# The start of the head-pair loop: scan rows and pair 1's weights loaded one block earlier, pair 0's rotary swap and duplication done by engines

**Trace summary.** One profiled execution on the slowest core, in us unless ns is written; L12 is line 12 of the kernel. 1 busy time (PEld: TensorE's weight loads), 2 busy tenths in 40 slices (PEclk: granted clock), 3 DMA queues, 4 the chain that ended last, 5 costly groups with the idle time before them and its releaser, 6 DMA issues. The chain is left out here.

```text
span 742.4 us, 8247 instructions; the slowest of 8 cores (725.2 to 742.4 us)
## 1 busy us (share of the span) xinstructions
PE 601.2 (81%) x2618; PEld 446.1 (60%) x2618; DVE 540.0 (73%) x814; ACT 392.4 (53%) x704; POOL 393.1 (53%) x362
## 2 busy tenths in 40 slices
PE   1868897779569899769637698999999999999555
PEld 0657663247458687548425586767677777777322
DVE  3586568437999999965455488888888888876365
ACT  3455552767533535224523657576767676766122
POOL 2153553006847474313355678778787878765100
PEclk9988999869979999888777899999999999999959
DMA  8621540356936373313241553534343433310070
GB/s 242 226 65 40 181 145 11 96 143 178 284 99 180 107 197 102 105 24 98 19 114 36 87 119 48 106 53 106 55 104 56 103 59 54 53 41 0 0 234 28
DMA packets 33770, 74.15 MB, mean 100 GB/s; under 512 B 5776, under 2 KB 11152, under 8 KB 33088
## 3 DMA queue, kind: packets, MB, share of 16 engines
q1 hardware_dynamic: 33728, 73.63, 39.7%
HBM read 62.41 MB, written 4.92 MB: 91 GB/s over the span
## 5 line engine op out<-in xcount | busy, mean ns | idle before, releaser
L1789 DVE TENSOR_TENSOR_SCAN scan_state<-scan_da,scan_state 128x512 f32<-128x512 f32 x64 | 105.3, 1645 | 12.9 <-POOL scan_state L1615 11.8
L1615 POOL TENSOR_TENSOR scan_state<-scan_u,scan_rows_b 128x512 f32<-128x512 f32 x64 | 99.3, 1551 | 13.8 <-DMA scan_rows_c<-bc_dram 13.8
L1626 POOL TENSOR_TENSOR scan_state<-scan_state,scan_rows_c 128x256 f32<-128x256 f32 x64 | 53.8, 841 | 68.8 <-DVE scan_state L1789 68.8
L1771 DVE TENSOR_REDUCE pair_nmax<-pair_s 128x1 f32<-128x512 f32 x64 | 43.8, 684 | 41.1 <-PE pair_s L1883 40.9
L112 POOL TENSOR_TENSOR ffn_wgu<-down_raw,ffn_wgu 128x1024 fp32r<-128x1024 f32 x14 | 37.2, 2655 | 63.6 <-ACT ffn_wgu L984 63.6
L1907 PE MATMUL pair_o<-pair_pt,pair_v 128*128 128x256 f32 x256 | 63.0, 390 | 4.4 <-DVE X L1784 2.4
L1907 PEld LDWEIGHTS pair_o<-pair_pt,pair_v 128*128 128x128 f32 x256 | 49.2, 194 | 14.6 <-issue 7.1
L1709 ACT COPY pair_pt<-pair_t 128x512 f32<-128x512 f32 x64 | 37.4, 585 | 34.2 <-PE pair_t L1924 34.2
L1628 POOL TENSOR_TENSOR scan_y<-scan_y,scan_state 128x256 f32<-128x256 f32 x64 | 52.0, 813 | 5.0
L1891 PE MATMUL pair_o<-pair_wo,pair_ot 128*128 128x512 f32 x112 | 52.6, 592 | 0.0
L1681 ACT ACTIVATE pair_probs<-pair_s,pair_nmax 128x512 f32<-128x512 f32 x64 | 44.0, 688 | 8.1 <-DVE pair_nmax L1771 8.0
(11 more groups left out here) (342 smaller groups left out, 1799.9 us busy)
## 6 DMA issues: line engine op xcount, KB each, us to landing
ternary_abs<-in_ffn_w SPq DMA_DIRECT2D x24, 352.0 KB, 3.7
ternary_raw<-in_ffn_w SPq DMA_DIRECT2D x24, 352.0 KB, 4.9
down_raw<-in_ffn_w SPq DMA_DIRECT2D x16, 512.0 KB, 6.7
pair_raw_q<-in_pair_w SPq DMA_DIRECT2D x8, 576.0 KB, 4.1
wq_dram<-ternary_quant SPq DMA_DIRECT2D x24, 176.0 KB, 3.2
wq<-wq_dram SPq DMA_DIRECT2D x3, 1408.0 KB, 12.8
ffn_draw<-in_ffn_w SPq DMA_DIRECT2D x16, 256.0 KB, 4.8
pair_wo<-in_pair_w SPq DMA_DIRECT2D x8, 512.0 KB, 6.3
```

Source lines behind the costliest of these rows:

```text
L1615: pool.tensor_tensor(st[:, m % 3], g.u[:, ct], rows_b[:, n % NROW], ALU.mult).then_inc(s["dbu"], 1)
L1626: pool.tensor_tensor(own, own, rows_c[:, n % NROW], ALU.mult).then_inc(s["z"], 1)
L1771: dve.tensor_reduce(nmax[:, q:q + 1], sc[q % 2][:], AX_X, ALU.max, negate=True).then_inc(s["nmax"], 1)
L1789: dve.tensor_tensor_scan(st[:, n % 3], da[:, n % 2], st[:, n % 3], 0.0, ALU.mult, ALU.add).then_inc(s["scan"], 1)
```

**Old kernel.**

| | before |
|---|---|
| median of 2 runs (lowest to highest) | 745.91 us (742.96 to 748.87) |
| the profiled execution | 744.21 us, span 742.4 us on core 1 |
| the other cores' spans | 725.2 to 740.9 us |
| the second block starts | at 363.97 us of the span |
| PE busy 366 to 390 us | 11.45 of 24 us, mean granted clock 0.71 |
| PE busy 500 to 550 us | 48.04 of 50 us, mean granted clock 1.00 |

**Reference program.**

```python
# attention: 16 heads (8 pairs), DN=128 plain + DR=64 rotary
q = (cq @ Wq_up.T + bq_up)                       # cq: 384 latents
q_rope = _rope(q[..., DN:], cos, sin)            # x1*cos - x2*sin, x1*sin + x2*cos
kvu = (c_kv @ Wkv_up.T + bkv_up)                 # k_nope, v
scores = (q_full @ k_full) / sqrt(DN + DR)
out = softmax(scores) @ v @ Wo.T
# scan: 16 states, 4 blocks of 128 channels on a core = 64 steps of 128x512
state = state * exp(d * A) + (d * u) * b
y += state * c
```

**Change tried.** Rows of `scan_rows` 0 to 2 and pair 1's `q` and `kv` weights are loaded by the first block's queue, behind its constants. For pair 0 alone, the half swap is made by four VectorE products of 32 partitions each that read the other quarter (with a subtraction, as the sign of the table is the other quarter's), and the duplication by four ScalarE copies of 64 partitions. Scans 0 and 1 come ahead of VectorE's first fill. ScalarE and GpSimd split pair 1's `q` weights at the start of the second block, `kv` a little later. Row 2 is no longer loaded in the loop, and pair 2's loads no longer stand behind pair 0's rotary DMAs.

```diff
 # latent_down, sync
+                for n in range(NROW):
+                    load_rows(sp, g, n)
+                for piece in ("q", "kv"):
+                    pair_load(sp, g, piece, 1)
 # latent_heads, sync
-                load_rows(0)
-                load_rows(1)
-                for piece in ("q", "kv"):
-                    pair_load(sp, g, piece, 1)
-                rotary(0)
                 for piece in ("q", "kv"):
                     pair_load(sp, g, piece, 2)
                 for r in range(PAIRS):
                     if r + 1 < PAIRS:
-                        load_rows(2 * r + 2)
+                        if r:
+                            load_rows(sp, g, 2 * r + 2)
                         rotary(r + 1)
 # gpsimd
                 dbu(0)
-                for m in range(AHEAD):
+                dbu(1)
+                for k in range(KQ):
+                    pair_lo(pool, g, "q", 1, k)
+                emit(0)
+                step(1)
+                pair_lo(pool, g, "kv", 1, 0)
+                for m in range(2, AHEAD):
                     step(m)
-                for piece in ("q", "kv"):
-                    for k in range(W1_CHUNKS[piece]):
-                        pair_lo(pool, g, piece, 1, k)
 # scalar
+                def rotary0_of(u):
+                    for k in range(2):
+                        act.copy(qr1[k * DR:(k + 1) * DR, 0, u], rot[u * DR:(u + 1) * DR]).then_inc(s["qr_dup0"], 1)
+
                 decay(0)
-                decay(1)
-                for n, f in enumerate(FIRST):
-                    fill(f)
-                    if n == 3:
-                        rotary(0)
-                    if n == 4:
-                        decay(2)
                 for k in range(KQ):
                     pair_hi(act, g, "q", 1, k)
+                decay(1)
+                for f in FIRST[:4]:
+                    fill(f)
+                rotary(0)
+                rotary0_of(0)
+                fill(FIRST[4])
+                rotary0_of(1)
+                decay(2)
+                pair_hi(act, g, "kv", 1, 0)
                 decay(3)
-                pair_hi(act, g, "kv", 1, 0)
 # vector
+                def rotate_turned0(k):
+                    dve.tensor_tensor(swapped[quarter(k)], qr[quarter(k ^ 1)], rope[quarter(k ^ 1), 1], ALU.mult).then_inc(s["rot2"], 1)
+                def rotate_sum0():
+                    dve.wait_ge(s["rot1"], 1)
+                    dve.wait_ge(s["rot2"], 4)
+                    dve.tensor_tensor(rot[:], rot[:], swapped[:], ALU.subtract).then_inc(s["rot"], 1)
+                scan(0)
+                scan(1)
                 rotate_a(0)
-                for n, f in enumerate(FIRST):
-                    fill(f)
-                    if n == 0:
-                        scan(0)
-                    if n == 3:
-                        rotate_b(0)
-                        scan(1)
-                    if n == 4:
-                        rotate_lo(0)
-                        scan(2)
+                fill(FIRST[1])
+                for k in range(4):
+                    rotate_turned0(k)
+                fill(FIRST[2])
+                rotate_sum0()
+                fill(FIRST[3])
+                rotate_lo(0)
+                scan(2)
+                fill(FIRST[4])
```

More of the change, by code:

```diff
@@ L64 @@
 W1_CHUNKS = {"q": KQ, "kv": 1}
+NROW = 3
 SCALE1 = float((DN + DR) ** -0.5)
@@ L1443, in pair_load, with load_rows @@
     sp.dma_start(g.raw[piece][:], g.dram["pair_w"][r, :, at:at + size]).then_inc(g.s[f"{piece}_load"], 16)
+def load_rows(sp, g, n):
+    if n >= NROW:
+        sp.wait_ge(g.s["dbu"], CT * (n - NROW + 1))
+        sp.wait_ge(g.s["z"], CT * (n - NROW + 1))
+    loaded = g.s[f"rows{n % NROW}"]
+    sp.dma_start(g.rows_b[:, n % NROW], g.bc_dram[n:n + 1].to_broadcast([P, NT])).then_inc(loaded, 16)
+    sp.dma_start(g.rows_c[:, n % NROW], g.bc_dram[NS + n:NS + n + 1, HALF:].to_broadcast([P, HALF])).then_inc(loaded, 16)
 def pair_load_o(sp, g, r):
@@ L1499, in latent_heads @@
         AHEAD, NSTEP = CT, CT * NS
-        NROW = 3
-        rows_b, rows_c = sb("scan_rows_b", [P, NROW, NT]), sb("scan_rows_c", [P, NROW, HALF])
+        rows_b, rows_c = g.rows_b, g.rows_c
         da = sb("scan_da", [P, 2, NT])
@@ L1541, in latent_heads @@
         slot = lambda r, u: 2 if u else r % 2
+        quarter = lambda k: slice(k * (DR // 2), (k + 1) * (DR // 2))
         norm_sem = (s["norm_dve"], s["norm_act"])
@@ L1565, in _ @@
             def _(sp):
[L1566 to L1571, removed]
                 def rotary(r):
@@ L1575, in rotary @@
                     sp.wait_ge(s["qr_in"], r + 1)
-                    if r:
-                        sp.wait_ge(s["rot"], r)
+                    sp.wait_ge(s["rot"], r)
                     for k in range(2 * U):
@@ L1597, in _ @@
                     if r + 1 < PAIRS:
-                        load_rows(2 * r + 2)
+                        if r:
+                            load_rows(sp, g, 2 * r + 2)
                         rotary(r + 1)
-                        load_rows(2 * r + 3)
+                        load_rows(sp, g, 2 * r + 3)
                     if r + 3 < PAIRS:
@@ L1620, in step, with emit @@
                 def step(m):
-                    n, ct = m // CT, m % CT
                     if m + 1 < NSTEP:
                         dbu(m + 1)
+                    emit(m)
+                def emit(m):
+                    n, ct = m // CT, m % CT
                     own = st[:, m % 3, HALF:]
@@ L1649, in rotary @@
                     act.wait_ge(s["rot"], r + 1)
+                    if r > 1:
+                        act.wait_ge(s["qr_dup"], DUP * (r - 1))
                     if r:
-                        act.wait_ge(s["qr_dup"], DUP * r)
                         act.wait_ge(s["qr_lo"], r)
@@ L1658, in fill @@
                     if kind == "qr":
+                        if r == 1:
+                            act.wait_ge(s["rot2"], 4)
+                        if r > 1:
+                            act.wait_ge(s["qr_swap"], SWAP * (r - 1))
                         if r:
-                            act.wait_ge(s["qr_swap"], SWAP * r)
                             act.wait_ge(s["rot1"], r)
@@ L1741, in rotate_a @@
                     dve.wait_ge(s["qr_in"], r + 1)
+                    if r == 1:
+                        dve.wait_ge(s["qr_dup0"], 2 * U)
                     if r:
@@ L1745, in rotate_a @@
                     dve.tensor_tensor(rot[:], qr[:], rope[:, 0], ALU.mult).then_inc(s["rot1"], 1)
+                def rotate_turned0(k):
[4 more added lines that the diff above has]
+                    dve.tensor_tensor(rot[:], rot[:], swapped[:], ALU.subtract).then_inc(s["rot"], 1)
                 def rotate_b(r):
-                    dve.wait_ge(s["qr_swap"], SWAP * (r + 1))
+                    dve.wait_ge(s["qr_swap"], SWAP * r)
                     dve.tensor_tensor(swapped[:], swapped[:], rope[:, 1], ALU.mult).then_inc(s["rot2"], 1)
                     dve.wait_ge(s["rot1"], r + 1)
-                    dve.wait_ge(s["rot2"], r + 1)
+                    dve.wait_ge(s["rot2"], r + 4)
                     dve.tensor_tensor(rot[:], rot[:], swapped[:], ALU.add).then_inc(s["rot"], 1)
@@ L1874, in scores @@
                         pe.wait_ge(s["f_lo"], low_place["qn", u, r] + 1)
-                        pe.wait_ge(s["qr_dup"], DUP * (r + 1))
+                        if r:
+                            pe.wait_ge(s["qr_dup"], DUP * r)
+                        else:
+                            pe.wait_ge(s["qr_dup0"], 2 * (u + 1))
                         pe.wait_ge(s["qr_lo"], r + 1)
@@ L1956, in stage_latent1 @@
         g.s = sems("pair", "c_load a_exp consts q_load q_hi q_lo kv_load kv_hi kv_lo o_load0 o_load1 rows0 rows1 rows2 dbu da scan z y f_ps f_hi f_lo "
-                           "qr_in qr_swap rot1 rot2 rot qr_hi qr_lo qr_dup s_ps nmax exp prec norm_dve norm_act t_ps2 pt_in o_ps ot_in w_ps x_add stats var eps rstd")
+                           "qr_in qr_swap rot1 rot2 rot qr_hi qr_lo qr_dup qr_dup0 s_ps nmax exp prec norm_dve norm_act t_ps2 pt_in o_ps ot_in w_ps x_add stats var eps rstd")
         g.raw = {piece: sb(f"pair_raw_{piece}", [P, W1_PIECES[piece][1]]) for piece in W1_CHUNKS}
@@ L1969, in stage_latent1 @@
         g.kr_of = [sb(f"latent_kr_of{u}", [P, NT], F32R) for u in range(2)]
+        g.rows_b, g.rows_c = sb("scan_rows_b", [P, NROW, NT]), sb("scan_rows_c", [P, NROW, HALF])
         latent_down(nc, g, s1)
```

**Effect.** Run time went down by 1.2%.

The changed kernel takes 734.58 us (median of 16 runs, 730.29 to 763.41), the kernel before 745.29 us (15 runs, 737.01 to 761.92). The ratio is 0.9883, interval 0.9848 to 0.9919: 1.2% faster, some 8.7 us.

The account below looks back on a forecast made before the run. The prediction took the pairs' prologue to be bound by latency, first of the scan rows. Gains of 8 + 4.2 + 3 = 15 us, plus perhaps 1 us, less about 0.5 us, gave 730.5 us, between 724 and 739.

Parts of the forecast that it names:

- The start is bound by the latency of the rows: Second block's start: GpSimd waits 13.80 us for the scan rows; VectorE and, 7.65 us, TensorE wait behind it.
- 8 us earlier: Pair 0's start: the first maximum, at 390.96 before, falls near 383.
- The chain: Operations from qr ready (368.9) through products, fills, sum, copy, duplication and decay (until 380.8) to the first maximum near 383.
- the 4.90 us that the scores waited for the duplication's DMA: Pair 0's first scores: a 4.90 us DMA wait, replaced in the forecast by engine operations.
- All of it goes: TensorE's 4.2 us wait for pair 1's low weights vanishes, as GpSimd splits them ahead of scan step 0.
- I count 3 us: Pair 1's second-split fill: 3 us of TensorE's 6.3 us wait go, as pair 2's weights load some 30 us earlier.
- Perhaps 1 us: TensorE: about 1 us won on matmuls that no longer run at half clock after a long stall.
- What is won before stays won: From 450 us on TensorE is busy all the time, so earlier gains last to the end.
- About 0.5 us for a first block that ends later: Latents' block: about 0.5 us lost, as weight loads there wait for pair 0's split.
- The sum of 15 us: Whole kernel: 8 us at the first maximum, 4.2 for low weights and 3 for pair 1's swap.
- The larger chance, 0.52: Whole kernel: chance 0.52 of faster by over 2%, against 0.46 for within 2% and 0.02 for slower by over 2%.

**Why the prediction had the direction right and its sum too large.**

The main cause of the measured gain is that the scan rows are in SBUF when the second block starts. Before, GpSimd waited 8.6 to 13.8 us for them in the two profiled executions; VectorE, in order, and through it TensorE waited too. With nothing changed but rows 0 to 2 loaded one block earlier, the stage (first decay to last maximum, mean of 8 cores) fell from 308.3 us, the average of two executions (307.2 in the one on the same chip), to 302.9, and the first maximum from 23.9 to 18.7 us after the block's start. The second cause is GpSimd's split of pair 1's weights ahead of its first scan outputs: with the split alone put back, the changed kernel's stage grew from 300.6 to 304.6 us. Against both works the third part: swap and duplication by engines, in the order in which they were built, cost 3.2 us, as the changed kernel with the DMAs instead took 297.4. So the rows take 5.4 us off the stage, the early split and the new order of the scans together 5.5 (302.9 to 297.4), of which the split alone measured 4.0, and the engine operations give back 3.2: the stage won 7.7 us, and the kernel 1.2%, about 8.7 us. The 1.5 us left to the new order was not tried by itself.

Point by point:

- The start is bound by the latency of the rows, and what stands behind them moves with them: right, and shown by the run in which only the rows were early.
- "8 us earlier" for the first maximum: mis-sized, and the largest miss. It came 5.1 us earlier on core 1 (27.0 to 21.9 us after the start) and 2.1 earlier on the average of all cores and both executions of before (23.9 to 21.8). Two things were wrong in it. The chain was too short: it had VectorE done with the multiplication of `qr`, the four quarter products that make the swap, three fills and the rotation's sum 11.2 us after the block's start (368.9 + 0.7 + 0.7 + 2.7 + 2.2 - 364.0), and the trace has it there at 14.8 (the fill from 382.79, 0.74 us long, less 368.73). The four products at 0.67 us were to make 2.7 us and took 4.66 beside GpSimd's work. The two scans ahead took 4.09 us, where one alone takes 1.22, and ended 5.5 us after the start, where the forecast had them over by 4.0 and `qr` next at 4.9. As a whole the engine operations delay the first maximum by 2.9 us (21.8 against 18.9 with DMAs). And the gain was taken from the slowest core of one execution, the one whose rows came last.
- That the engine operations replace a costly wait for DMAs was taken for granted, and is what failed. The forecast struck out the 4.90 us that the scores waited for the duplication's DMA and put the operations in its place; it did not ask what the DMAs cost once the rows are early. With early loads and the DMAs kept, the scores still waited 4.98 us, and yet the first maximum came at 18.9 us. The first score tile was complete 18.9 us after the start with either way; with the engine operations the maximum then stood behind scan 2, whose decay ScalarE began at 19.3 us, behind TensorE's last fill (held up 4.51 us by the products) and its own copies, and at 12.6 us with the DMAs. So the 2.9 us go through the order of ScalarE and VectorE. Whether the engine operations with that decay, or the maximum, placed earlier would cost less was not tried, nor the swap and the duplication one by one.
- "All of it goes" of TensorE's 4.2 us for pair 1's low weights: right. No such wait is left, and the part is worth 4.0 us of stage.
- "I count 3 us" for pair 1's swap standing behind pair 2's weights: mis-sized, again by the choice of core. On core 1 TensorE's wait at pair 1's scores fell from 6.3 to 4.2 us, but on the mean of the 8 cores of the same execution only from 4.4 to 4.2.
- "Perhaps 1 us" of matmuls that no longer run at half clock: too small on core 1. The two kernels are level from 451.0 us before and 442.0 after, both 227.5 us ahead of the last maximum. Between the first maximum and there TensorE was busy 48.63 us before and 44.42 after; by the time of one matmul that is some 3 us less for the same 211 matmuls, my estimate (48.63 / 216 and 44.42 / 211). The rows are of before and then of after (stretch, its length, busy us of TensorE, weight load, VectorE, ScalarE and GpSimd, granted clock, DMA share, GB/s):

```profile
391.00:451.00 60.00, 48.63 (x216) 38.78 (x216) 39.28 (x55) 33.69 (x70) 40.92 (x39) 0.87 0.40 75
```

```profile
390.60:442.00 51.40, 44.42 (x211) 36.09 (x212) 41.85 (x56) 33.88 (x70) 42.27 (x39) 0.93 0.32 68
```

- "What is won before stays won": right. Core 1 won 13.7 us in the stage, and its time from the last maximum to the end was 63.9 us before and after.
- About 0.5 us for a first block that ends later: not seen. The latents' block took 33.9 us before and 34.1 after on the mean of the 8 cores, with three more rows and two more weight loads in its queue.

The sum of 15 us is close to core 1's 13.7, and partly by luck: of the 8.6 us won there behind the first maximum the forecast had 8.2 (4.2 + 3 + 1), but TensorE's idle time fell by only 4.4 us, as it now waited 4.5 us for the first softmax tiles (0.9 before), and its busy time by 4.2. 745.91 less the 7.7 of the average core would have been 738, and the measured 734.58 lies between that and the forecast 730.5. The larger chance, 0.52, stood on more than 2% and rested on core 1's terms, too; the measured 1.2% is in the class that was given 0.46.

The contention that the sum missed shows directly: a quarter product takes 0.68 us while GpSimd is idle, 0.72 to 1.64 us in the changed kernel, and 1.10 to 1.64 with the split of pair 1's weights late, when GpSimd was on scan steps. On the same three cores the maximum, whose input is in PSUM, stayed at 658 to 693 ns. The Trainium skill, SBUF — State Buffer, section "🔬 SBUF: two separate sides", says that VectorE and GpSimd share a pair of ports as an exclusive lock, taken also by a VectorE operation with two SBUF inputs against a GpSimd operation that reads SBUF. The trace agrees: the four products read two SBUF tiles, and they took 2.82 us with GpSimd idle and 4.66 beside it. In which order single operations held each other up was not tried.

**What to carry to other kernels.**

A DMA issued at the head of a block whose first instruction needs its data was a wait at full length here, 8.6 to 13.8 us and different on each core: move such loads into the block before when their memory allows. Size the gain by the mean over cores and, if there are two, over executions; the page shows the slowest core, and that was core 1 in one execution, with the longest wait for the rows (13.8 us), and core 2 in the other, with 8.8 us and the shortest stage of all (304.0), because it had begun late. And replace a DMA by engine operations only after the queue ahead of it has been cleared, with the operations priced as they run beside GpSimd, and look at what their new order holds up: here, with the queue cleared, the DMAs were cheaper by 3.2 us than the operations in the order tried.

**What was not expected of the hardware.**

- With the same instructions in the same execution of the kernel before, the rows landed after 10.4 us on core 1 and 6.2 us on core 7. The DMA view of each core around the block's start (KB each, median us to landing), core 1 first:

```profile
scan_rows_c<-bc_dram SPq DMA_DIRECT2D x2, 128.0 KB, 10.4
```

```profile
scan_rows_c<-bc_dram SPq DMA_DIRECT2D x2, 128.0 KB, 6.2
```

  With the rows alone loaded earlier the cores' stage lengths went from a spread of 9.6 us (304.9 to 314.5; 7.9 in the second execution) to 1.4 (302.2 to 303.6).
- GpSimd pays as well when both work: three subtractions of `pair_w` took 5.22 us beside VectorE's scans, and 2.89 us before the change, while VectorE waited for GpSimd. Core 1, after and then before:

```profile
371.23 5.22 POOL L113 TENSOR_TENSOR pair_w<-pair_raw_q,pair_w 128x384 fp32r<-128x384 f32 x3
```

```profile
401.67 2.89 POOL L112 TENSOR_TENSOR pair_w<-pair_raw_q,pair_w 128x384 fp32r<-128x384 f32 x3
```
